# Regrouping the order of work at the start, at the first group's end and around the output rows of a graph layer

## The chip, the cores and the metric

The kernel runs on one core of one Trainium2 chip. The metric is the device time of one execution in microseconds (us), and the median of several executions is what counts. TensorE is called PE here, VectorE DVE, ScalarE ACT, GpSimd POOL and SyncE SP. Each engine works through its own list of instructions in order; semaphores hold an instruction back until others are done.

## The reference

```python
x, adj: (4096, 256) float32, (4096, 4096) int32 of 0 and 1
mask = (adj > 0).astype(x.dtype)
deg = jnp.sum(mask, axis=1, keepdims=True)
agg = mask @ x / jnp.maximum(deg, 1.0)
self_f = x @ W_self + b_self
nb_f = agg @ W_nb + b_nb
combined = jnp.concatenate([self_f, nb_f], axis=-1)
out = combined @ W_comb + b_comb
out = jax.nn.relu(out)
result = _layernorm(x + out, axis=-1)      # each row by its own mean and variance, eps 1e-5
```

## The kernel before, in words

The large product is `mask @ x`. It is done as one level of Strassen's scheme: each pair of blocks gives seven products, called `Q4, Q2, Q1, Q5, Q7, Q3, Q6` in the order in which PE makes them, one PSUM bank `q[...]` each. The result rows are worked in four **groups** (`G` = 4, numbered 0 to 3) and each group's contraction in eight **units** (`U` = 8). Units are counted through, `v = 8 g + u`, so unit 9 is the second unit of group 1.

A unit goes this way. SP loads two tiles of `adj` of 1 MB each into a ring of three buffers (`load_adj`, L236; a load waits for the conversion that empties its buffer). ACT turns each tile into bytes (`convert_half`, L312) in one of four slots of `ring`; a slot is free when PE has finished the unit four before. DVE adds the degrees' counts and makes the sums and differences that the seven products need (`operands`, L482 to L502). PE multiplies: 28 matmuls per unit, four for each product (`product`, L726).

When a group's seven banks are full, ACT copies three of them to SBUF (`copies`, L346), DVE adds up the products into `c_t` (`posts_first` L521 to L527, then `posts_second` L532 to L541), and only then may PE overwrite the banks with the next group: `wait_bank` makes the fifth product of the new group's first unit wait for L532, the sixth for L538 and the seventh for L541. During the next group PE multiplies `c_t` by the folded weight in four steps (`w_pair` j = 0 to 3, L781, one after each of four units). DVE adds each result to `z` (`pre`, L578), then the residual and the row statistics (`residual` L586, `row_stats` L595 and L598). The pair j of `w_pair` uses the same bank `aux` as pair j - 1 and so waits for `pre` of pair j - 1; on DVE that `pre` stands behind `operands` of the sixth, seventh or eighth unit's predecessor (L656 to L660: operands of units 2, 3, 4, then `pre` 0, operands 5, `pre` 1, operands 6, `pre` 2, operands 7, `pre` 3). POOL makes the reciprocal square roots. ACT normalises eight row tiles (`normalise`, L350) and stores them in two transfers of 512 KB (L406): in groups 1 to 3 right behind `copies(g)`, for the group before.

The start is different. PE warms up on zeros (L791), folds `w_self` with the combining weight (`fold`, L704), ACT copies the result to `ws` (L369), and PE makes 13 `z_pair`s (L719, eight hardware matmuls each) ahead of unit 0; `xt` tiles for them come in a ring of three. Meanwhile DVE drains them (`add_z`, L429) and makes sums of `x` (`combine`, L453 to L459). ACT finds a bound of `x` (L330); its maximum is reduced on DVE (L623), turned by PE (L811), reduced again (L626), spread by PE (L813), and becomes `scale` (L630 to L637), which ACT and DVE need to split `x` into two halves of float16 (`split_hi` L321 and L323, `split_lo` L465 and L470).

Of the kernel before, what the change touches and what calls it, by code (L numbers as in the profile page):

```python
# [58 lines left out]
def gnn_layer(nc, adj_t, x_rows, x_t, w_nb, w_self, b_cols, b_comb, out):  # L59
    with ExitStack() as ctx:  # L60
# [6 lines left out]
        def sem(name):  # L67
            return ctx.enter_context(nc.semaphore(name))
# [63 lines left out]
        x_landed = [sem(f"x_landed{c}") for c in range(CHUNKS)]  # L132
        ws_landed = sem("ws_landed")
        wn_landed = sem("wn_landed")
# [87 lines left out]
        def _(sp):  # L222
# [14 lines left out]

            sp.dma_start(ws_in, w_self).then_inc(ws_landed, 16)
            load_xt(0)
# [56 lines left out]
        def _(act):  # L296
# [51 lines left out]
            def normalise(batch, tile, i):  # L348
                act.wait_ge(norm_ready, batch + 1)
                nc.scalar.activation(z[:, tile, :], z[:, tile, :], ACT.Identity,  # L350
                                     bias=shift[:, i:i + 1], scale=r[:, i:i + 1]).then_inc(o_ready, 1)

            def copies(g):
                copy_product(g, 0, Q4)
                copy_product(g, 1, Q1)
                copy_product(g, 2, Q5)
# [10 lines left out]
            nc.scalar.activation(top[:], step_bias[:], ACT.Sigmoid, bias=step_bias[:]).then_inc(table_set, 1)  # L367
            act.wait_ge(ws_product, 1)
            nc.scalar.activation(ws[:], aux[:].rearrange("p (k n) -> p k n", k=KD), ACT.Copy).then_inc(ws_ready, 1)  # L369
            bound(0)  # L370
# [19 lines left out]
            convert(U)  # L390
            convert(U + 1)
            for g in range(G):
                if g > 0:
                    for u in range(2, U):
                        convert(U * g + u)
                if g < G - 1:
                    if g > 0:
                        convert(U * (g + 1))
                        convert(U * (g + 1) + 1)
                copies(g)  # L400
                if g > 0:
                    for b in range(H):
                        for t in range(T):
                            normalise(g - 1, KP * b + T * (g - 1) + t, T * b + t)
                        act.wait_ge(o_ready, 2 * T * (g - 1) + T * (b + 1))
                        act.dma_start(out[b, g - 1], z[:, KP * b + T * (g - 1):KP * b + T * g, :]).then_inc(stored, 16)  # L406
            def store_last(j):
# [16 lines left out]
        def _(dve):  # L424
# [193 lines left out]
            add_z(4)  # L618
            combine(3)
            add_z(5)  # L620
            add_z(6)
            dve.wait_ge(bound_done, CHUNKS)
            nc.vector.tensor_reduce(rm[:], rm8[:], AX.X, ALU.max).then_inc(rm_ready, 1)  # L623
            dve.wait_ge(rm_turned, 1)
            dve.wait_ge(consts_set, 3)
            nc.vector.tensor_reduce(gm[0:1, 0:1], aux[0:1, 0:P], AX.X, ALU.max).then_inc(gm_ready, 1)  # L626
            add_z(7)
            dve.wait_ge(gm_spread, 1)
# [23 lines left out]
            for g in range(G):  # L652
# [47 lines left out]
        def _(pe):  # L700
# [7 lines left out]
            def z_pair(m):  # L708
                c = m // 2
                if m % 2 == 0:  # L710
                    pe.wait_ge(xt_landed[c], 16)
                if m >= AHEAD + 1:
                    pe.wait_ge(z_copied, m - ADDED)
                elif AHEAD > m >= 6:
                    pe.wait_ge(z_drained, m - 5)
                for i in range(2):
                    for k in range(KD):
                        at = k * GROUP + (2 * (m % 2) + i) * P
                        last = nc.tensor.matmul(z_bank(m)[:, i * D:(i + 1) * D], xt[:, c % XT, at:at + P], ws[:, k, :],  # L719
                                                start=(k == 0), stop=(k == KD - 1))  # L720
                last.then_inc(z_done, 1)
# [68 lines left out]
            for _ in range(WARM):  # L790
                nc.tensor.matmul(q[0][:], warm[:, 0:P], warm[:, 0:512], start=True, stop=True)  # L791
            pe.wait_ge(ws_landed, 16)
            fold(aux, ws_in).then_inc(ws_product, 1)
            pe.wait_ge(ws_ready, 1)
            for m in range(AHEAD):
# [10 lines left out]
                if m == 3:  # L806
                    pe.wait_ge(bias_ready, 1)
                if m == 7:
                    pe.wait_ge(rm_ready, 1)
                    pe.wait_ge(ident_set, 1)  # L810
                    nc.tensor.matmul(aux[0:1, 0:P], rm[:, 0:1], ident[:], start=True, stop=True).then_inc(rm_turned, 1)  # L811
                    pe.wait_ge(gm_ready, 1)
                    nc.tensor.matmul(aux[:, 0:2], ones[0:1, 0:P], gm[0:1, 0:2], start=True, stop=True).then_inc(gm_spread, 1)  # L813
# [115 lines left out]
```

## Time and profile before

| what | value |
|---|---|
| median of 3 runs | 280.28 us (279.26 to 282.33) |
| the profiled execution | 280.38 us |
| its span, first to last instruction | 278.3 us |
| mean granted TensorE clock | 0.989 of full speed |
| PE busy | 263.4 us, 95% of the span |
| DVE, ACT busy | 207.2 us (74%), 178.3 us (64%) |
| read from HBM, written | 76.68 MB, 4.19 MB |

The profiled execution lies 0.1 us from the median, and 2.1 us of it lie outside the span. A matmul's row starts somewhat before the one ahead of it ends, so starts, not ends, are to be subtracted from each other.

### The profile page before, as it was taken

What the parts mean: (1) busy time and instruction counts of PE and PEld (TensorE: products, weight loads), DVE (VectorE), ACT (ScalarE), POOL (GpSimd) and SP (SyncE); (2) the same over time, 40 slices, a digit from 0 to 9 for tenths busy, and PEclk for the clock granted to TensorE, in tenths of its full rate; (3) what the DMA queues carried; (4) which work ended last, traced back from release to release, by engine and by line L of the source; (5) the groups of instructions that cost most, each with busy time, mean ns of one, the idle gap of its engine ahead of it and who ended that gap; (6) DMA issues with size and microseconds to landing.
All of it is one profiled execution on the core that took longest, in us unless ns stands there. A gap on an engine that the chain in (4) does not pass through costs nothing.

```text
span 278.3 us, 3439 instructions
## 1 busy us (share of the span) xinstructions
PE 263.4 (95%) x1251; PEld 145.8 (52%) x1251; DVE 207.2 (74%) x424; ACT 178.3 (64%) x149; POOL 13.2 (5%) x31
## 2 busy tenths in 40 slices
PE   7998999999999699999999999999999999899990
PEld 4786853455554235555444455554444545444880
DVE  1089899999974996988839456898595479882783
ACT  2475999988878967444478855745788667405222
POOL 1000000000000000000030000000300000021033
PEclk9999999999999979999999999999999999999998
DMA  7999999988889999888766799998868999000303
GB/s 256 414 415 411 419 395 356 343 329 298 305 334 383 353 380 365 301 305 299 272 233 253 293 353 344 358 313 340 281 267 277 385 324 370 24 2 8 144 18 135
DMA packets 13697, 81.10 MB, mean 291 GB/s; under 512 B 1648, under 2 KB 2032, under 8 KB 5488
## 3 DMA queue, kind: packets, MB, share of 16 engines
q1 hardware_dynamic: 11952, 76.68, 74.2%
q10 hardware_dynamic: 1728, 4.20, 3.9%
q8 instruction: 10, 0.16, 0.2%
q14 instruction: 7, 0.06, 0.1%
HBM read 76.68 MB, written 4.19 MB: 291 GB/s over the span
## 4 chain that ended last, share of the span: by engine, by line
PE 59%; DVE 13%; DMA 12%; ACT 10%; issue 4%; ACTq 1%; POOL 0%; DVEq 0%; POOLq 0%
PE q L726 41%; DMA adj_sb<-adj_t 12%; ACT ring L312 6%; PE aux L781 5%; ACT z L350 3%; PE q L864 2%; PE q L719 2%; PE q L737 2%; PE aux L719 2%; DVE ring L497 2%; DVE z L429 1%; PE q L791 1%; DVE st L470 1%; DVE acc L486 1%; PE aux L704 1%
## 5 line engine op out<-in xcount | busy, mean ns | idle before, releaser
L726 PE MATMUL q<-ring,st 128*128 128x512 fp8e3 x864 | 192.1, 381 | 4.0 <-DVE scratch L532 2.5
L312 ACT ACTIVATE ring<-adj_sb,step_bias 128x2048 uint8<-128x2048 int32 x64 | 126.7, 1998 | 53.1 <-DMA adj_sb<-adj_t 31.4
L726 PEld LDWEIGHTS q<-ring,st 128*128 128x128 f16 x864 | 84.2, 98 | 106.1 <-DVE scratch L532 3.0
L486 DVE TENSOR_TENSOR acc<-acc,ring 128x1024 uint16<-128x1024 uint16 x28 | 19.3, 689 | 23.9 <-ACT ring L312 23.9
L497 DVE TENSOR_TENSOR ring<-ring 128x768 int32<-128x768 int32 x32 | 30.4, 951 | 0.1
L502 DVE TENSOR_TENSOR ring<-ring,neg 128x512 int32<-128x512 int32 x32 | 22.1, 692 | 3.4
L719 PE MATMUL q<-ws,scratch 128*128 128x256 f32 x104 | 23.3, 382 | 0.7 <-ACT ws L369 0.7
L781 PE MATMUL aux<-wn,scratch 128*128 128x256 f32 x96 | 23.0, 382 | 0.6 <-DVE z L578 0.5
L719 PEld LDWEIGHTS q<-ws,scratch 128*128 128x128 f32 x104 | 19.5, 190 | 3.9 <-ACT ws L369 1.1
L781 PEld LDWEIGHTS aux<-wn,scratch 128*128 128x128 f32 x96 | 18.0, 190 | 5.2 <-DVE z L578 2.0
L495 DVE TENSOR_TENSOR acc<-acc,ring 128x1024 uint16<-128x1024 uint16 x28 | 19.1, 683 | 0.0
L346 ACT ACTIVATE scratch<-q 128x512 f32<-128x512 f32 x12 | 6.9, 591 | 15.5 <-PE q L726 15.5
L275 POOL TENSOR_SCALAR ve<-mv 128x8 f32<-128x8 f32 (+2 forms) x6 | 1.4, 240 | 259.9 <-DVE mv L598 259.9
L350 ACT ACTIVATE z<-z,shift,r 128x256 f32<-128x256 f32 x24 | 12.4, 589 | 1.3 <-ACT z L350 1.3
L595 DVE BATCH_NORM_STATS2 stats<-z 128x6 f32<-128x256 f32 x32 | 12.0, 418 | 0.5
L361 ACT ACTIVATE z<-z,shift,r 128x256 f32<-128x256 f32 x7 | 3.9, 593 | 13.0 <-POOL shift L280 12.6
L586 DVE SCALAR_TENSOR_TENSOR z<-z,x_flat 128x512 f32<-128x512 f32 x16 | 11.0, 685 | 0.1
L578 DVE SCALAR_TENSOR_TENSOR z<-aux,rdeg,z 128x256 f32<-128x256 f32 x24 | 10.4, 475 | 0.0
L330 ACT ACTIVATE adj_sb<-x_flat 128x1024 f32<-128x1024 f32 x8 | 8.4, 1055 | 2.9 <-DMA x_flat<-x_rows 2.5
L489 DVE TENSOR_SCALAR neg<-ring 128x512 uint16<-128x512 uint16 x32 | 9.1, 285 | 0.0
L492 DVE TENSOR_SCALAR ring<-ring 128x512 uint16<-128x512 uint16 x32 | 9.1, 285 | 0.0
L323 ACT ACTIVATE st<-comb,scale 128x1280 f16<-128x1280 f32 x5 | 6.8, 1356 | 2.8 <-DVE comb L459 2.8
(89 smaller groups left out, 171.6 us busy)
## 6 DMA issues: line engine op xcount, KB each, us to landing
adj_sb<-adj_t SPq DMA_DIRECT2D x64, 1024.0 KB, 6.9
scratch<-x_t SPq DMA_DIRECT2D x8, 512.0 KB, 8.1
x_flat<-x_rows SPq DMA_DIRECT2D x8, 512.0 KB, 8.9
out<-z ACTq DMA_DIRECT2D x6, 512.0 KB, 2.6
out<-z ACTq DMA_DIRECT2D x3, 256.0 KB, 2.0
ring<-w_self SPq DMA_DIRECT2D x1, 512.0 KB, 3.6
ring<-w_nb SPq DMA_DIRECT2D x1, 512.0 KB, 5.7
bc<-b_comb ACTq DMA_DIRECT2D x1, 128.0 KB, 5.0
```

The costliest lines, as they stand in the source:

```text
L312: nc.scalar.activation(ring[:, v % SLOTS, k, 0:4, :], adj_sb[:, n % ADJ, :, :], ACT.Sigmoid, bias=step_bias[:], scale=STEP).then_inc(conv_ ...
L350: nc.scalar.activation(z[:, tile, :], z[:, tile, :], ACT.Identity, bias=shift[:, i:i + 1], scale=r[:, i:i + 1]).then_inc(o_ready, 1)
L486: nc.vector.tensor_tensor(lanes, lanes, slot[:, :, 2:4, :].bitcast(U16), ALU.add).then_inc(summed, 1)
L495: nc.vector.tensor_tensor(lanes, lanes, slot[:, :, 0:2, :].bitcast(U16), ALU.add).then_inc(summed, 1)
L497: nc.vector.tensor_tensor(slot[:, :, 4:7, :].bitcast(I32), slot[:, :, 0:3, :].bitcast(I32), slot[:, :, NEG22, :].bitcast(I32).unsqueeze(2) ...
L502: nc.vector.tensor_tensor(slot[:, :, 1:3, :].bitcast(I32), slot[:, :, 1:3, :].bitcast(I32), neg11[:].bitcast(I32).unsqueeze(2).to_broadcas ...
L578: nc.vector.scalar_tensor_tensor(out=z[:, at, :], in0=bank[:, i * D:(i + 1) * D], scalar=rdeg[:, 2 * j + i:2 * j + i + 1], in1=z[:, at, :] ...
L586: nc.vector.scalar_tensor_tensor(out=z[:, at:at + 2, :], in0=z[:, at:at + 2, :], scalar=0.0, in1=x_sb[:, j // 2, tile:tile + 2, :], op0=AL ...
L595: nc.vector.bn_stats(stats[:, 2 * j + i, :], z[:, tile0(g, j) + i, :]).then_inc(stats_ready, 1)
L719: last = nc.tensor.matmul(z_bank(m)[:, i * D:(i + 1) * D], xt[:, c % XT, at:at + P], ws[:, k, :], start=(k == 0), stop=(k == KD - 1))
L726: last = nc.tensor.matmul(q[j][:], st[:, u, part, LEFT[j], k, :], ring[:, (U * g + u) % SLOTS, k, RIGHT[j], :].bitcast(F8), start=(u == 0 ...
L781: last = nc.tensor.matmul(bank[:, i * D:(i + 1) * D], c_t[:, c, j // 2, at:at + P], wn[:, c, :], start=(c == 0 and i == 0), stop=(c == KD ...
```

## The change

There are four edits.

1. `w_self` comes in two transfers, each with the half of the rows that one contraction step needs. The fold takes one step as soon as its half has landed, into two banks, and ACT copies the two results one by one; `z_pair` starts with the first.
2. DVE reduces the bound of `x` right behind `add_z(4)`, and `combine(3)` moves behind the scale. PE turns the maximum behind `z_pair(6)` and spreads it behind `z_pair(7)`.
3. At the end of group 0 DVE runs `posts_second(0)` ahead of `operands(9)`; ACT makes the three copies between the two halves of unit 9's conversion.
4. Groups 0 and 1 are normalised one group later, two row tiles behind each of the conversions of units 2 to 5, with a store behind every second pair. Group 2 is normalised where it was.

```diff
-            sp.dma_start(ws_in, w_self).then_inc(ws_landed, 16)
+            for k in range(KD):
+                sp.dma_start(ws_in.rearrange("p (s k) n -> p s k n", k=KD)[:, :, k, :],
+                             w_self.rearrange("p (s k) n -> p s k n", k=KD)[:, :, k, :]).then_inc(ws_landed[k], 16)
...
+            def normalise_pair(g, j):
+                b = j // 2
+                for i in range(2):
+                    normalise(g, tile0(g, j) + i, 2 * j + i)
+                if j % 2 == 1:
+                    act.wait_ge(o_ready, 2 * T * g + T * (b + 1))
+                    act.dma_start(out[b, g], z[:, KP * b + T * g:KP * b + T * (g + 1), :]).then_inc(stored, 16)
...
-            pe.wait_ge(ws_landed, 16)
-            fold(aux, ws_in).then_inc(ws_product, 1)
-            pe.wait_ge(ws_ready, 1)
+            for k in range(KD):
+                pe.wait_ge(ws_landed[k], 16)
+                for a in range(KD):
+                    last = nc.tensor.matmul((aux, q[Q6])[a][:, 0:D], ws_in[:, k, a * P:(a + 1) * P], ws_in[:, KD + k, :],
+                                            start=(k == 0), stop=(k == KD - 1))
+                    if k == KD - 1:
+                        last.then_inc(ws_product, 1)
...
-            act.wait_ge(ws_product, 1)
-            nc.scalar.activation(ws[:], aux[:].rearrange("p (k n) -> p k n", k=KD), ACT.Copy).then_inc(ws_ready, 1)
+            for a in range(KD):
+                act.wait_ge(ws_product, a + 1)
+                nc.scalar.activation(ws[:, a, :], (aux, q[Q6])[a][:, 0:D], ACT.Copy).then_inc(ws_ready, 1)
...
-            convert(U + 1)
             for g in range(G):
                 if g > 0:
                     for u in range(2, U):
                         convert(U * g + u)
+
+                        if g > 1 and u < 2 + T:
+                            normalise_pair(g - 2, u - 2)
...
-                copies(g)
-                if g > 0:
-                    for b in range(H):
-                        for t in range(T):
-                            normalise(g - 1, KP * b + T * (g - 1) + t, T * b + t)
-                        act.wait_ge(o_ready, 2 * T * (g - 1) + T * (b + 1))
-                        act.dma_start(out[b, g - 1], z[:, KP * b + T * (g - 1):KP * b + T * g, :]).then_inc(stored, 16)
+                if g == 0:
+                    convert_half(U + 1, 0)
+                    copies(g)
+                    convert_half(U + 1, 1)
+                else:
+                    copies(g)
+            for j in range(T):
+                normalise_pair(G - 2, j)
...
                 posts_first(g)
-                if g < G - 1:
+                if g == 0:
+                    posts_second(g)
+                    operands(U + 1)
+                elif g < G - 1:
                     operands(U * (g + 1) + 1)
-                if g < G - 1:
                     posts_second(g)
```

PE at the start, from the first fold to the last `z_pair` ahead of unit 0. Before:

```order
2 L704 MATMUL aux<-ring 128x256 x4
3 L719 MATMUL q<-ws,scratch 128x256 x8
4 L704 MATMUL q<-ring 128x256 x4
5 L803 MATMUL q<-ring,comb 128x256 x4
6 L719 MATMUL q<-ws,scratch 128x256 x24
7 L811 MATMUL aux<-ident,rm 1x128
8 L813 MATMUL aux<-gm,ones 128x2
9 L719 MATMUL q<-ws,scratch 128x256 x20
```

Now:

```order
2 L814 MATMUL aux<-ring 128x256
3 L814 MATMUL q<-ring 128x256
4 L814 MATMUL aux<-ring 128x256
5 L814 MATMUL q<-ring 128x256
6 L738 MATMUL q<-ws,scratch 128x256 x8
7 L721 MATMUL q<-ring 128x256 x4
8 L826 MATMUL q<-ring,comb 128x256 x4
9 L738 MATMUL q<-ws,scratch 128x256 x20
10 L834 MATMUL aux<-ident,rm 1x128
11 L738 MATMUL q<-ws,scratch 128x256 x4
12 L837 MATMUL aux<-gm,ones 128x2
13 L738 MATMUL q<-ws,scratch 128x256 x20
```

The two small matmuls of the maximum stood together behind eight `z_pair`s (32 matmuls); now the first stands behind seven and one `z_pair` lies between them.

DVE at the same time, behind `add_z(4)`, the row that reads `q0`. Before:

```order
20 L429 TENSOR_TENSOR z<-q0,bias 128x512
21 L453 TENSOR_TENSOR z<-x_flat 128x256
22 L455 TENSOR_TENSOR z<-x_flat 128x2x2x128
23 L459 TENSOR_TENSOR z<-x_flat 128x512
24 L429 TENSOR_TENSOR z<-q1,bias 128x512
25 L429 TENSOR_TENSOR z<-q2,bias 128x512
26 L623 TENSOR_REDUCE rm<-rm8 128x1
27 L626 TENSOR_REDUCE gm<-aux 1x1
28 L429 TENSOR_TENSOR z<-q3,bias 128x512
29 L630 COPY top<-aux 128x1
```

Now:

```order
20 L444 TENSOR_TENSOR z<-q0,bias 128x512
21 L635 TENSOR_REDUCE rm<-rm8 128x1
22 L444 TENSOR_TENSOR z<-q1,bias 128x512
23 L639 TENSOR_REDUCE gm<-aux 1x1
24 L444 TENSOR_TENSOR z<-q2,bias 128x512
25 L643 COPY top<-aux 128x1
26 L645 TENSOR_SCALAR power<-top 128x1
27 L648 TENSOR_SCALAR unscale<-power 128x1
28 L650 RECIPROCAL scale<-unscale 128x1
29 L468 TENSOR_TENSOR z<-x_flat 128x256
```

The reduction comes four rows earlier on DVE for each of its parts, and the three rows of `combine(3)` (to `z`) now follow the scale.

DVE at the end of group 0, from the last row of `posts_first` on. Before:

```order
121 L527 TENSOR_TENSOR scratch<-scratch 128x512
122 L486 TENSOR_TENSOR acc<-acc,ring 128x1024
123 L489 TENSOR_SCALAR neg11<-ring 128x512
124 L492 TENSOR_SCALAR ring<-ring 128x2x256
125 L495 TENSOR_TENSOR acc<-acc,ring 128x1024
126 L497 TENSOR_TENSOR ring<-ring 128x2x384
127 L502 TENSOR_TENSOR ring<-ring,neg11 128x2x256
128 L532 TENSOR_TENSOR scratch<-scratch,q4 128x512
129 L537 TENSOR_TENSOR scratch<-scratch,q5 128x512
130 L538 TENSOR_TENSOR scratch<-q5,scratch 128x512
131 L541 TENSOR_TENSOR scratch<-scratch,q6 128x512
```

Now:

```order
121 L542 TENSOR_TENSOR scratch<-scratch 128x512
122 L547 TENSOR_TENSOR scratch<-scratch,q4 128x512
123 L552 TENSOR_TENSOR scratch<-scratch,q5 128x512
124 L553 TENSOR_TENSOR scratch<-q5,scratch 128x512
125 L556 TENSOR_TENSOR scratch<-scratch,q6 128x512
126 L501 TENSOR_TENSOR acc<-acc,ring 128x1024
127 L504 TENSOR_SCALAR neg11<-ring 128x512
128 L507 TENSOR_SCALAR ring<-ring 128x2x256
129 L510 TENSOR_TENSOR acc<-acc,ring 128x1024
130 L512 TENSOR_TENSOR ring<-ring 128x2x384
131 L517 TENSOR_TENSOR ring<-ring,neg11 128x2x256
```

The four sums that empty the banks came behind the six rows of unit 9's operands and now come ahead of them.

ACT from the end of group 0 to group 2. Before:

```order
40 L312 ACTIVATE ring<-adj_sb,step_bias 128x2048 x4
41 L346 ACTIVATE scratch<-q 128x512 x3
42 L312 ACTIVATE ring<-adj_sb,step_bias 128x2048 x16
43 L346 ACTIVATE scratch<-q 128x512 x3
44 L350 ACTIVATE z<-z,shift,r 128x256 x4
45 L406 DMA out<-z 128x1024
46 L350 ACTIVATE z<-z,shift,r 128x256 x4
47 L406 DMA out<-z 128x1024
48 L312 ACTIVATE ring<-adj_sb,step_bias 128x2048 x16
```

Now:

```order
41 L314 ACTIVATE ring<-adj_sb,step_bias 128x2048 x3
42 L348 ACTIVATE scratch<-q 128x512 x3
43 L314 ACTIVATE ring<-adj_sb,step_bias 128x2048 x17
44 L348 ACTIVATE scratch<-q 128x512 x3
45 L314 ACTIVATE ring<-adj_sb,step_bias 128x2048 x2
46 L352 ACTIVATE z<-z,shift,r 128x256 x2
47 L314 ACTIVATE ring<-adj_sb,step_bias 128x2048 x2
48 L352 ACTIVATE z<-z,shift,r 128x256 x2
49 L361 DMA out<-z 128x1024
50 L314 ACTIVATE ring<-adj_sb,step_bias 128x2048 x2
51 L352 ACTIVATE z<-z,shift,r 128x256 x2
```

The copies of group 0 come one conversion earlier, and the eight normalised tiles with their two stores no longer stand between the copies of group 1 and the conversion of unit 18.

## Rows read from the trace of the kernel before

**Rows 1.** The page: busy time by engine, PE's granted clock in 40 slices

```profile
PE 263.4 (95%) x1251; PEld 145.8 (52%) x1251; DVE 207.2 (74%) x424; ACT 178.3 (64%) x149; POOL 13.2 (5%) x31
...
PEclk9999999999999979999999999999999999999998
```

**Rows 2.** What PE waited for at the start: us in total, times, longest us

```profile
PE aux L811 <- DVE rm L623: 0.8, 1, 0.8
PE q L719 <- ACT ws L369: 0.7, 1, 0.7
```

**Rows 3.** Timeline of PE, group 0 to 1: start, us, instruction, idle before

```profile
85.34 8.92 PE L726 MATMUL q<-ring,st 128*128 128x512 fp8e3 x40
...
96.76 1.04 PE L726 MATMUL q<-ring,st 128*128 128x512 fp8e3 x4 [2.50 <-DVE scratch L532]
...
107.42 1.89 PE L781 MATMUL aux<-wn,scratch 128*128 128x256 f32 x8
109.15 6.21 PE L726 MATMUL q<-ring,st 128*128 128x512 fp8e3 x28
115.19 1.89 PE L781 MATMUL aux<-wn,scratch 128*128 128x256 f32 x8
```

**Rows 4.** Windows, 97.96 to 107.59: busy time of each engine, PE's clock, DMA share, GB/s

```profile
97.96:107.59 9.63, 9.63 (x37) 4.22 (x38) 8.50 (x17) 6.01 (x3) 0.00 (x0) 0.82 1.00 390
```

**Rows 5.** Timeline of DVE and ACT, group 0 to 1

```profile
87.56 2.00 ACT L312 ACTIVATE ring<-adj_sb,step_bias 128x2048 uint8<-128x2048 int32 x1 [0.59 <-DMA adj_sb<-adj_t]
89.47 1.55 ACT L346 ACTIVATE scratch<-q 128x512 f32<-128x512 f32 x3
...
92.75 0.69 DVE L486 TENSOR_TENSOR acc<-acc,ring 128x1024 uint16<-128x1024 uint16 x1
...
96.02 0.68 DVE L532 TENSOR_TENSOR scratch<-scratch,q 128x512 f32<-128x512 f32 x1
...
104.08 2.00 ACT L312 ACTIVATE ring<-adj_sb,step_bias 128x2048 uint8<-128x2048 int32 x1 [0.49 <-DMA adj_sb<-adj_t]
```

**Rows 6.** Timeline of ACT, groups 2 and 3

```profile
146.31 2.06 ACT L350 ACTIVATE z<-z,shift,r 128x256 f32<-128x256 f32 x4
...
151.36 5.79 ACT L312 ACTIVATE ring<-adj_sb,step_bias 128x2048 uint8<-128x2048 int32 x3 [0.48 <-ACT z L350]
...
207.38 5.79 ACT L312 ACTIVATE ring<-adj_sb,step_bias 128x2048 uint8<-128x2048 int32 x3 [0.47 <-ACT z L350]
214.39 2.00 ACT L312 ACTIVATE ring<-adj_sb,step_bias 128x2048 uint8<-128x2048 int32 x1 [1.22 <-DMA adj_sb<-adj_t]
...
232.51 2.00 ACT L312 ACTIVATE ring<-adj_sb,step_bias 128x2048 uint8<-128x2048 int32 x1 [0.63 <-DMA adj_sb<-adj_t]
```

**Rows 7.** Timeline of PE, groups 2 and 3

```profile
164.61 6.21 PE L726 MATMUL q<-ring,st 128*128 128x512 fp8e3 x28
170.92 1.99 PE L781 MATMUL aux<-wn,scratch 128*128 128x256 f32 x8
...
227.33 1.99 PE L781 MATMUL aux<-wn,scratch 128*128 128x256 f32 x8 [0.47 <-DVE z L578]
...
237.96 2.76 PE L726 MATMUL q<-ring,st 128*128 128x512 fp8e3 x12 [0.87 <-DVE ring L502]
```

**Rows 8.** DMA queues: packets, MB, share of 16 engines over the span

```profile
q1 hardware_dynamic: 11952, 76.68, 74.2%
q10 hardware_dynamic: 1728, 4.20, 3.9%
```

**Rows 9.** Windows around the stores of group 1's turn, columns as in Rows 4

```profile
140.00:153.00 13.00, 13.00 (x69) 5.99 (x68) 8.75 (x16) 10.01 (x14) 2.08 (x3) 1.00 0.63 245
...
160.00:187.00 27.00, 26.89 (x124) 14.16 (x122) 20.27 (x45) 16.09 (x9) 0.00 (x0) 1.00 0.97 343
```

**Rows 10.** Timeline of DVE and PE at the start

```profile
29.36 0.69 DVE L429 TENSOR_TENSOR z<-q,bias 128x512 f32<-128x512 f32 x1 [1.16 <-PE q L719]
...
42.82 0.39 PE L726 MATMUL q<-ring,st 128*128 128x512 fp8e3 x1 [0.43 <-DVE ring L502]
```

More of the change, by code:

```diff
@@ L132, in gnn_layer @@
         x_landed = [sem(f"x_landed{c}") for c in range(CHUNKS)]
-        ws_landed = sem("ws_landed")
+        ws_landed = [sem(f"ws_landed{k}") for k in range(KD)]
         wn_landed = sem("wn_landed")
@@ L618, in _ @@
             add_z(4)
-            combine(3)
-            add_z(5)
-            add_z(6)
             dve.wait_ge(bound_done, CHUNKS)
             nc.vector.tensor_reduce(rm[:], rm8[:], AX.X, ALU.max).then_inc(rm_ready, 1)
+            add_z(5)
             dve.wait_ge(rm_turned, 1)
@@ L626, in _ @@
             nc.vector.tensor_reduce(gm[0:1, 0:1], aux[0:1, 0:P], AX.X, ALU.max).then_inc(gm_ready, 1)
-            add_z(7)
+            add_z(6)
             dve.wait_ge(gm_spread, 1)
@@ L637, in _ @@
             nc.vector.reciprocal(scale[:], unscale[:]).then_inc(scale_ready, 1)
+            combine(3)
+            add_z(7)
             add_z(8)
@@ L715, in z_pair @@
                     pe.wait_ge(z_drained, m - 5)
-                for i in range(2):
-                    for k in range(KD):
+                for k in range(KD):
+                    if m == 0:
+                        pe.wait_ge(ws_ready, k + 1)
+                    for i in range(2):
                         at = k * GROUP + (2 * (m % 2) + i) * P
                         last = nc.tensor.matmul(z_bank(m)[:, i * D:(i + 1) * D], xt[:, c % XT, at:at + P], ws[:, k, :],
-                                                start=(k == 0), stop=(k == KD - 1))
+                                                start=(k == 0 and i == 0), stop=(k == KD - 1 and i == 1))
                 last.then_inc(z_done, 1)
@@ L791, in _ @@
                 nc.tensor.matmul(q[0][:], warm[:, 0:P], warm[:, 0:512], start=True, stop=True)
-            pe.wait_ge(ws_landed, 16)
-            fold(aux, ws_in).then_inc(ws_product, 1)
-            pe.wait_ge(ws_ready, 1)
+            for k in range(KD):
+                pe.wait_ge(ws_landed[k], 16)
[4 more added lines that the diff above has]
+                        last.then_inc(ws_product, 1)
             for m in range(AHEAD):
@@ L807, in _ @@
                     pe.wait_ge(bias_ready, 1)
-                if m == 7:
+                if m == 6:
                     pe.wait_ge(rm_ready, 1)
@@ L811, in _ @@
                     nc.tensor.matmul(aux[0:1, 0:P], rm[:, 0:1], ident[:], start=True, stop=True).then_inc(rm_turned, 1)
+                if m == 7:
                     pe.wait_ge(gm_ready, 1)
```

## The prediction

> **What bounds the kernel now.** I read the page first: PE is busy for 263.4 of 278.3 us, and its granted clock is at the upper of its two levels (2.4 GHz) in all of 40 slices but the last, where the work has ended, and the fifteenth, about 97 to 104 us [rows 1]. So PE sets the end nearly everywhere, and a change pays where it takes away idle time of PE or that dip, and nowhere else. The list of PE's waits then gives the small ones of the start: 0.8 us for the row maximum, 0.7 us for the copy of the folded weight [rows 2]. The timeline shows the large one. In the first unit of group 1 the fifth product waits 2.50 us for L532, the sum that empties its bank, and from 97.96 us to 107.59 us the mean granted clock is 0.82 of full speed [rows 3, 4].
>
> The price of that place is best taken from starts. From 85.34 us, the second product of unit 7, to 107.42 us, the first `w_pair` of group 1, PE makes 80 matmuls in 22.08 us (40, 4 and then 36 more) [rows 3]. Undisturbed, 28 of them take 115.19 - 109.15 = 6.04 us, 0.2157 us each [rows 3], so 80 take 17.26 us. The difference is **4.82 us**: 2.5 us of waiting, 0.16 us for the next bank, some 1.9 us of matmuls at the lower level (1.2 GHz), and the rest edges.
>
> Behind it PE waits in group 3, and there the loads of `adj` stand behind the wait. The second `w_pair` waits 0.47 us for `pre`, and at 237.96 us PE has stood 0.87 us for unit 30's operands [rows 7]. Conversions of ACT come every (232.51 - 214.39) / 6 = 3.02 us there, held by the loads [rows 6], which is 347 GB/s for tiles of 1.05 MB; in group 2 the DMA engines have a share of 0.97 [rows 9] and the second `w_pair` comes 170.92 - 164.61 = 6.31 us after its unit's start where 6.04 us would do [rows 7]. PE needs a pair of tiles every 7.77 us with a `w_pair` and every 6.04 us without one, so this stretch has little to give.
>
> **Edit 3, the sums ahead of unit 9's operands.** Before, unit 9's second conversion ran from 87.56 us, the copies began at 89.47 us, `posts_first` was done by 92.75 us, then `operands(9)` took 96.02 - 92.75 = 3.27 us, and only then came L532 [rows 5]. Unit 7's products end every 0.86 us from 85.34 us: the second at 86.2 us, the third (Q1) at 87.1, the fourth (Q5) at 87.9 us, the last at 90.5 us. With the copies between the halves, the last copy ends near 88.6 us. `posts_first` can start at 87.7 us behind the reciprocal and is done near 90.3 us; `posts_second` (four sums of 0.6 us, two of them with 0.2 us of semaphore) runs to 93.0 us. PE asks for the fifth bank 4 x 0.86 us after 90.6 us, at 94.1 us, and it is free at 91.0 us. So L532, L538 and L541 are all in time. What is late next: `operands(9)` now runs from 93.0 us to 96.3 us, and PE wants it at 90.6 + 6.04 = 96.7 us. It fits, with 0.4 us to spare. With no stall of 2.5 us the clock should not fall either; stalls of 0.4 to 0.9 us elsewhere cost no level [rows 1, 2, 7]. This edit takes away the 4.82 us at this place.
>
> It does not keep all of it. Unit 9's second conversion is put off from 87.56 to about 88.7 us, and with it the load into its buffer; three buffers pass that on at a reduced size. The `w_pair` 1 of group 1 needs `pre` 0, which stands on DVE behind `operands(12)`. Unit 12's last conversion ran 104.08 to 106.08 us behind its load [rows 5]; its operands and `pre` 0 take 3.27 + 0.87 us, so the bank is free at 110.3 us at the best and 111.3 us if the load comes 1 us later. PE, 4.82 us earlier, wants it at 115.19 - 4.82 = 110.4 us. From both ends: nothing is lost, or 1.5 us with the later load and PE's earlier start; I take **0.6 us lost**, nearer the case where the delay is passed on half.
>
> **Edits 1 and 2, the start.** The copy of 512 columns for which PE waited 0.7 us [rows 2] is cut in two, and the first half runs beside the last fold matmul, so about 0.6 us of PE go. The price is one more DMA issue on SP, ahead of every load; the warm-up matmuls cover the second half of `w_self`. The wait for the maximum (0.8 us [rows 2]) goes too, with the shorter one behind it, since it is reduced four rows earlier and a `z_pair` lies between. But PE is not what ends the start. Unit 1's matmuls start at 42.82 us and wait 0.43 us for DVE [rows 10], so DVE's chain decides. Of that chain, the edits take away the 1.16 us for which `add_z(8)` waited for PE [rows 10] and add a wait of 0.5 to 0.9 us for the spread maximum; the chain's beginning moves 0.6 us forward with the fold. PE's own last `z_pair` hangs on a load which DMA engines at full share bring. I take **0.7 us**, between nothing (the DMA decides) and 1.2 us (0.6 of the fold and all of the 1.16, less the new wait).
>
> **Edit 4, the rows two by two.** In group 2's beginning ACT was busy with rows and stores until 151.36 us, in group 3's until 207.38 us [rows 6]. The slot that the next conversion needs is free when PE is done with the sixth unit, four matmuls before the group's end: 150.1 and 206.1 us. So the conversions start 1.2 us earlier. Then a pair of row tiles stands behind units 18 and 26, 2.06 / 2 = 1.03 us of ACT [rows 6], which gives it back for the fourth tile and those behind it; later pairs lie in ACT's waits for loads, such as 1.22 and 0.63 us [rows 6]. What counts is the stores. They ran where the DMA engines had a share of 0.63, with full buffers; now each falls into a stretch with 0.97 [rows 9]. The stores' queue used 3.9% of 278.3 us for 4.20 MB [rows 8], 10.9 us, so a store of 0.52 MB takes 1.36 us of all engines. Two of them lie ahead of unit 30's operands.
> Bounds for a group: if stores cost the loads nothing, the 1.2 us are gained where PE waits (0.27 us at the second `w_pair` [rows 7] and less at the third, 0.6 us at the most, in group 2; 1.2 of 0.47 + 0.87 us in group 3); if they cost in full, 2 x 1.36 - 1.2 = 1.5 us are lost. I take +0.2 us in group 2, where `w_pair` 3 has over 1 us of slack, and +0.5 us in group 3, nearer to the full price than to none, since the engines are at 0.97: **+0.7 us** together, between -1.8 and +3.0 us.
>
> The Trainium skill speaks against this edit: "DMA: Bandwidth & Descriptors", section "Issuing engines are not separate DMA queues", says that transfers issued by ScalarE and SyncE run on the same 16 engines and interleave. By that rule the stores cost in full, +3.0 us instead of +0.7 us; that is the first rival. The trace of before can't show it, because its stores ran beside full buffers.
>
> **The sum.** 280.38 - 4.82 + 0.6 - 0.7 + 0.7 = **276.2 us**, by the profiled execution, which lies 0.1 us from the median. The end, from 242 us on, is the same list of work.
>
> **The rivals.**
> - *Stores in full.* Both groups lose 1.5 us, and the stall ahead of unit 30 grows from 0.87 to about 2.4 us; at 2.50 us the clock fell and cost 1.9 us [rows 3, 4]. Then 280.38 - 4.82 + 0.6 - 0.7 + 3.0 + 1.9 = 280.4 us, no gain at all. For it: the share of 0.97. Against it: a share of 1.00 went with 390 GB/s elsewhere [rows 4], so 0.97 at 343 GB/s [rows 9] need not be all that the engines can move.
> - *Stores for nothing.* Writes pass beside the reads; 275.5 - 1.8 = 273.7 us, and 273.1 us if group 1 loses nothing either.
> - *The loads pull group 1 back.* The 0.6 us become 2.5 us, 1.5 us at `w_pair` 1 and 1.0 us at `w_pair` 2, if every load from unit 11 to 13 comes 1 us later and nothing is caught up between. 278.1 us. For it: ACT waited for loads ahead of 87.56 us and of 104.08 us [rows 5], and the DMA share was 1.00 [rows 4]. Against it: once PE is ahead, a unit lasts 7.77 us and two tiles 5.4 us at 390 GB/s [rows 3, 4], so the delay must shrink.
> - *Slower.* Long stalls with a fall of the clock in both groups 2 and 3: pairs of rows delay each load's issue as well (1.03 us twice per group). 280.4 + 1.9 for the second fall + 1.1 = 283.4 us. It decides once PE stands longer than some value between 0.87 us (no fall [rows 7]) and 2.50 us (a fall [rows 3]) in group 2 as well, which before had 0.27 us [rows 7].
>
> **How the numbers follow.** The forecast case 0.55, with 274.7 to 277.8 us as its own range; stores in full 0.14; stores for nothing 0.15; group 1 pulled back 0.12; slower 0.04. The range for 8 in 10 reaches into the rivals from 273.4 to 279.4 us. A measurement of this kernel can tell about 1%, 2.8 us. Faster by more than that (under 277.5 us) are nearly all of the forecast case, stores for nothing and a part of the third: 0.68. Slower by more than that: 0.03. The rest, 0.29, is no change.
>
> **What would show each step.** No wait of PE for the sum that reads `q4`, the granted clock at 1 around 98 to 102 us and 17.3 us for the 80 matmuls: edit 3 right. PE's wait at the second `w_pair` of group 1 up to 1 us: the give-back. Unit 1's matmuls starting near 42.1 us: the start. In groups 2 and 3: conversions still every 3.0 us or slower, and PE's stall ahead of unit 30's operands, 1 to 2 us in the forecast, 2.4 us by the rival. The prediction is wrong if the stall at the first bank is only moved to `operands(9)`, or if the clock falls at another place.

## The result, and the profile after

The changed kernel takes 279.0 us (276.43 to 280.92, 17 runs), the kernel before beside it 280.37 us (278.55 to 283.6, 17 runs): a ratio of 0.9943, 95% interval 0.992 to 0.9966. That is 1.6 us less, where 4.1 us less were forecast; the time lies in the range and in the "no change" of the chances. The ratios here and below leave out executions in a slower state, the medians and ranges hold them, and the profiles of e7 and e10 are of such slower executions. The profiled execution took 277.92 us, 2.46 us less than that of before.

The page, with the rows that answer to [rows 1, 8]:

```profile
PE 262.5 (95%) x1251; PEld 146.6 (53%) x1251; DVE 207.1 (75%) x424; ACT 178.1 (65%) x150; POOL 13.7 (5%) x31
...
PEclk9799999999999999999999999999999999999997
...
q1 hardware_dynamic: 12352, 76.68, 73.2%
```

The dip of the clock at the fifteenth slice is gone; there is a new one in the second, from 7 to 14 us. The bytes loaded are the same, in 400 more packets. PE's waits (answering to [rows 2]):

```profile
PE q L738 <- DMA scratch<-x_t: 2.6, 2, 2.0
```

Both waits of [rows 2] are gone, and so is that for L532; in their place PE waits 2.6 us for `x_t`. PE's timeline at five places shows where the time went:

```profile
8.90 5.39 PE L738 MATMUL q<-ws,scratch 128*128 128x256 f32 x16 [2.04 <-DMA scratch<-x_t]
...
38.89 9.30 PE L745 MATMUL q<-ring,st 128*128 128x512 fp8e3 x41
...
87.75 17.43 PE L745 MATMUL q<-ring,st 128*128 128x512 fp8e3 x80
105.01 1.89 PE L800 MATMUL aux<-wn,scratch 128*128 128x256 f32 x8
...
121.46 1.99 PE L800 MATMUL aux<-wn,scratch 128*128 128x256 f32 x8 [0.75 <-DVE z L593]
...
161.48 1.89 PE L800 MATMUL aux<-wn,scratch 128*128 128x256 f32 x8
...
216.93 1.89 PE L800 MATMUL aux<-wn,scratch 128*128 128x256 f32 x8
...
235.41 2.76 PE L745 MATMUL q<-ring,st 128*128 128x512 fp8e3 x12 [1.05 <-DVE ring L517]
```

The same places of before, besides those of [rows 3, 7]: PE's first `z_pair`s, unit 0, and the first `w_pair`s of groups 2 and 3.

```profile
7.98 3.72 PE L719 MATMUL q<-ws,scratch 128*128 128x256 f32 x16 [0.69 <-ACT ws L369]
...
36.18 6.21 PE L726 MATMUL q<-ring,st 128*128 128x512 fp8e3 x28
...
162.88 1.89 PE L781 MATMUL aux<-wn,scratch 128*128 128x256 f32 x8
...
218.93 1.89 PE L781 MATMUL aux<-wn,scratch 128*128 128x256 f32 x8
```

Subtracting starts gives the change stage by stage:

| from one place to the next | lead of the changed kernel at its end | change in the stage | forecast |
|---|---|---|---|
| start to 85.34 / 87.75 us | -2.41 | +2.41 | -0.7 |
| the 80 matmuls across the groups' border | 2.41 | -4.82 | -4.82 |
| group 1 and its end, to 162.88 / 161.48 us | 1.40 | +1.01 | +0.6 |
| group 2 to 218.93 / 216.93 us | 2.00 | -0.60 | } +0.7 |
| group 3 to unit 30, 237.96 / 235.41 us | 2.55 | -0.55 | } |

Edit 3 brought at its place exactly what was forecast (22.08 us became 105.01 - 87.75 = 17.26 us). The window of [rows 4] now:

```profile
97.96:107.59 9.63, 9.63 (x46) 5.07 (x45) 7.12 (x13) 7.74 (x5) 0.00 (x0) 1.00 0.98 402
```

The clock is full. But in these two executions the start costs 3.1 us more than forecast, and edit 4, which should have cost 0.7 us, goes with a gain of 1.15 us in groups 2 and 3.

One profile is one execution, and the mean granted clock, which is on record for all of them, shows how far it speaks for the others. Of the 17 executions of the changed kernel the profiled one has the lowest (0.987); 12 have 0.992 to 0.997. So a fall as that of the second slice is not the rule, and yet the median lies 1.1 us above the profiled execution; where the others lose this, no profile shows. Of the 51 executions of the kernel before that ran beside the experiments, 28 have a mean clock of 0.986 to 0.989 and a median of 280.8 us, and 23 have 0.991 to 0.996 and a median of 279.4 us. The profiled one (0.989) belongs to the first group. So the 4.82 us, with their fallen clock, seem to be the price of the place in little more than half of the executions.

### The profile page after: what moved, and what is told of

It is laid out like the page before. It is cut to its first block, busy times and chain, and to the rows that moved or that the text cites. A ratio compares the mean times of both kernels' runs of the same rounds, so it can differ in the third digit from the quotient of the medians.

```text
span 275.8 us, 3441 instructions
## 1 busy us (share of the span) xinstructions
PE 262.5 (95%) x1251; PEld 146.6 (53%) x1251; DVE 207.1 (75%) x424; ACT 178.1 (65%) x150; POOL 13.7 (5%) x31
## 4 chain that ended last, share of the span: by engine, by line
PE 49%; DVE 19%; DMA 17%; ACT 9%; issue 4%; SPq 0%; POOL 0%; DVEq 0%; POOLq 0%; ACTq 0%
PE q L745 32%; DMA adj_sb<-adj_t 14%; ACT ring L314 8%; PE q L738 6%; PE aux L800 4%; DVE st L485 3%; DVE ring L512 3%; PE q L888 3%; DMA scratch<-x_t 2%; PE q L756 2%; DVE st L480 2%; DVE acc L501 2%; DVE acc L510 2%; DVE comb L470 1%; DVE comb L474 1%
## 5 line engine op out<-in xcount | busy, mean ns | idle before, releaser
L745 PE MATMUL q<-ring,st 128*128 128x512 fp8e3 x864 | 189.9, 379 | 1.2 <-DVE ring L517 1.0
L738 PE MATMUL q<-ws,scratch 128*128 128x256 f32 x104 | 25.6, 403 | 2.7 <-DMA scratch<-x_t 2.6
L738 PEld LDWEIGHTS q<-ws,scratch 128*128 128x128 f32 x104 | 20.6, 202 | 7.1 <-DMA scratch<-x_t 4.0
```

Source lines behind the costliest of these rows:

```text
L745: last = nc.tensor.matmul(q[j][:], st[:, u, part, LEFT[j], k, :], ring[:, (U * g + u) % SLOTS, k, RIGHT[j], :].bitcast(F8), start=(u == 0 ...
```

## The experiments

Twelve kernels, each measured beside the kernel before (median 280.27 us for e1 to e4, 280.62 us for e5 to e8, 280.20 us for e9 to e12). Where two experiments are compared, the difference is that of their ratios to before; 0.001 is 0.28 us. The diffs are shortened; `...` marks what is left out.

**e1: the whole change, but `w_self` in one transfer.** The fold in two banks and the two copies stay.

```diff
-            for k in range(KD):
-                sp.dma_start(ws_in.rearrange("p (s k) n -> p s k n", k=KD)[:, :, k, :],
-                             w_self.rearrange("p (s k) n -> p s k n", k=KD)[:, :, k, :]).then_inc(ws_landed[k], 16)
+            sp.dma_start(ws_in, w_self).then_inc(ws_landed[0], 16)
...
-                pe.wait_ge(ws_landed[k], 16)
+                if k == 0:
+                    pe.wait_ge(ws_landed[0], 16)
```

> The changed kernel with w_self in one transfer again, the rest of edit 1 kept. Theory A (the two transfers of short pieces hold up every load behind them): the first z_pair starts near 7.4 us instead of 8.90 us, the clock stays at its upper level from there on, unit 0 starts near 36 us instead of 38.9 us, and the time is 2.5 to 3.3 us under the changed kernel, about 276.0 us. Theory B (the late xt load is chance, or comes of the order of the fold): as the changed kernel, within 0.8 us of 279.0 us. Theory C (the start doesn't matter, since DVE's chain ends it anyway): the first z_pair is early but the time falls by less than 1 us.

276.89 us (276.75 to 277.42), ratio 0.9881 (0.9856 to 0.9907): 1.7 us faster than the whole change. PE's timeline:

```profile
7.07 3.69 PE L736 MATMUL q<-ws,scratch 128*128 128x256 f32 x16
...
26.67 9.56 PE L736 MATMUL q<-ws,scratch 128*128 128x256 f32 x40 [1.18 <-DMA scratch<-x_t]
36.07 12.14 PE L743 MATMUL q<-ring,st 128*128 128x512 fp8e3 x55
...
120.10 1.99 PE L798 MATMUL aux<-wn,scratch 128*128 128x256 f32 x8 [1.74 <-DVE z L591]
```

The first `z_pair` starts 1.83 us earlier than with two transfers and 0.91 us earlier than in the profile of before; against e3, e4, e5, e8, e9 and e12, which have the same start there (7.22 to 7.50 us), it is 0.15 to 0.43 us. Yet unit 0 starts at 36.07 us, where it did before (36.18 us): the lead is waited out for `x_t`. Theory A has its signs right (an early first `z_pair`, a full clock, unit 0 near 36 us) and its gain of 2.5 to 3.3 us too large.

**e2: the kernel before with edit 1 alone** (its diff is edit 1 of the change).

> The kernel before with edit 1 alone. Theory A: slower than before by 2 to 3 us, about 282.8 us, with the first z_pair near 8.9 us and a granted clock under 0.9 between 10 and 20 us. Theory B: 0 to 0.7 us faster than before, 279.9 us. Theory C: within 0.5 us of before.

281.18 us (12 runs), ratio 1.0037 (1.0007 to 1.0067): 1.0 us slower than before. PE's timeline:

```profile
8.47 3.72 PE L724 MATMUL q<-ws,scratch 128*128 128x256 f32 x16 [2.07 <-DMA scratch<-x_t]
...
37.05 9.26 PE L731 MATMUL q<-ring,st 128*128 128x512 fp8e3 x41
...
97.55 1.04 PE L731 MATMUL q<-ring,st 128*128 128x512 fp8e3 x4 [2.50 <-DVE scratch L535]
98.75 7.94 PE L731 MATMUL q<-ring,st 128*128 128x512 fp8e3 x36 [0.16 <-DVE scratch L541]
```

Here 2.07 us of waiting for `x_t` cost no level of the clock (16 matmuls in 3.72 us, not 5.39 us), and the 2.50 us in front of unit 9 cost none either (36 matmuls in 7.94 us). So unit 0 is late by 0.87 us only, and Theory A's 2 to 3 us were too much; a loss there is, since the interval lies above 1. In the profiled execution of the changed kernel the fallen clock adds 5.39 - 3.72 = 1.67 us to it.

**e3: the kernel before with edit 3 alone; e4: with edit 4 alone** (diffs as in the change).

> The kernel before with edit 3 alone (the sums ahead of unit 9's operands, the copies between the halves of its conversion). By the prediction: the 80 matmuls to the first w_pair take 17.3 us instead of 22.1 us, up to 1.5 us is given back at w_pair 1 or 2, and the time falls by 3.5 to 4.8 us, about 276.2 us. Rival, that the gain of this edit is smaller than the profile says because later loads pull the rest back: it falls by 1 to 2.5 us, about 278.5 us.

> The kernel before with edit 4 alone (rows and stores of groups 0 and 1 two by two among the conversions one group later). By the prediction's forecast +0.7 us, by its rival of stores that cost in full +3 to +5 us (283.4 us or more), by the rival of stores for nothing -1.8 us (278.5 us). The trace of the changed kernel, in which group 2 has lost its 0.6 us of waits and group 3 has 1.05 us instead of 1.3 us left, speaks for -1 us, 279.3 us.

e3: 277.42 us (6 runs), ratio 0.991 (0.9884 to 0.9936), 2.5 us less. The 80 matmuls take 102.37 - 84.86 = 17.51 us; then 0.50 us of waiting comes at `w_pair` 1 of group 1, and 1.82 us at unit 30 where it was 0.87 us [rows 7]. PE's lead over before is 107.42 - 102.37 = 5.05 us behind the 80 matmuls and 237.96 - 234.81 = 3.15 us at unit 30. So the edit works at its place, but the time falls as the rival of e3 has it (1 to 2.5 us), and by less than the 4.82 - 0.6 = 4.2 us of the prediction.

e4: 278.62 us (6 runs), ratio 0.9932 (0.9906 to 0.9958), 1.9 us less; the stall of 2.49 us in front of unit 9 is there, group 2 has no wait of PE, unit 30 waits 1.28 us. The forecast had this edit cost 0.7 us; the time is that of *Stores for nothing* (278.5 us).

**e5: edits 3 and 4, the start as before.**

> The kernel before with edits 3 and 4, without edits 1 and 2. If edits 1 and 2 gain nothing even with one transfer of w_self (the loads of xt end the start anyway), it is as the changed kernel with one transfer, 276.9 us, within 0.8 us. If they gain the 0.7 us of the prediction, it is 277.6 us or more. If edits 3 and 4 simply add up (2.5 and 1.9 us), it is 276.0 us.

277.92 us (276.84 to 281.89, 6 runs), ratio 0.9894 (0.9845 to 0.9943), 3.0 us less. Alone the two bring 2.5 + 1.9 us, so about 1.4 us are lost to each other (as much as half the width of e5's interval). Against e1 it is 0.4 us slower, within the intervals, so edits 1 and 2 bring nothing that can be told even with one transfer. PE's waits show what takes them back, in group 1, group 2 and at unit 30:

```profile
119.85 2.00 PE L794 MATMUL aux<-wn,scratch 128*128 128x256 f32 x8 [1.71 <-DVE z L589]
...
176.44 2.00 PE L794 MATMUL aux<-wn,scratch 128*128 128x256 f32 x8 [0.87 <-DVE z L589]
...
234.91 2.77 PE L739 MATMUL q<-ring,st 128*128 128x512 fp8e3 x12 [1.01 <-DVE ring L513]
```

**e6: the whole change, two transfers, but each partition's share of one is a single piece of 2 KB** (`w_self` is laid out in that order in memory). **e7: one transfer, but in pieces of 1 KB**, four to a partition, landing in an idle buffer of `adj`.

```diff
 e6
...
-                sp.dma_start(ws_in.rearrange("p (s k) n -> p s k n", k=KD)[:, :, k, :],
-                             w_self.rearrange("p (s k) n -> p s k n", k=KD)[:, :, k, :]).then_inc(ws_landed[k], 16)
+                sp.dma_start(ws_in[:, 2 * k:2 * k + 2, :], w_self[:, 2 * k:2 * k + 2, :]).then_inc(ws_landed[k], 16)
...
 e7
...
-        ws_in = w_in[:, 0:1024].rearrange("p (k n) -> p k n", k=2 * KD)
+        ws_in = adj_sb[:, 1].bitcast(F32)[:, :, 0:D]
...
```

> The changed kernel with w_self still in two transfers, each laid out so that a partition's part is one piece of 2 KB instead of two of 1 KB. Theory A1 (the short pieces are what holds up the loads): as with one transfer, 276.9 us, first z_pair by 7.6 us. Theory A2 (the second transfer itself, with its issue time on SP, is what holds them up): as the changed kernel, 279 us, first z_pair at 8.5 us or later.

> The changed kernel with one transfer of w_self that lands with gaps in an idle buffer, so that it has four pieces of 1 KB per partition. Theory A1 (short pieces): about as slow as the changed kernel, 278.5 to 279 us, with first z_pair after 8 us. Theory A2 (second transfer): 276.9 us, first z_pair by 7.6 us.

e6: 278.07 us (6 runs), ratio 0.9895 (0.9849 to 0.9942). e7: 277.75 us (6 runs), ratio 0.9892 (0.9851 to 0.9932). Both are as e5, whose start is that of before (0.9894). SP's timeline, before, after and e6:

```profile
0.79 0.38 SPq L238 DMA_DIRECT2D ring<-w_self  x1
1.23 0.42 SPq L229 DMA_DIRECT2D scratch<-x_t  x1
```

```profile
0.79 1.30 SPq L239 DMA_DIRECT2D ring<-w_self  x2
2.14 0.59 SPq L229 DMA_DIRECT2D scratch<-x_t  x1
```

```profile
0.79 0.83 SPq L239 DMA_DIRECT2D ring<-w_self  x2
1.67 0.42 SPq L229 DMA_DIRECT2D scratch<-x_t  x1
```

And the chain of work, start and duration of the first `x_t`, after and e6:

```profile
2.14 6.72 DMA scratch<-x_t
```

```profile
1.67 5.40 DMA scratch<-x_t
```

Two issues of 2 KB pieces take 0.83 us, two of 1 KB pieces 1.30 us, and the transfer behind them takes 6.72 us to land instead of 5.40 us. In e6 PE waits 0.67 us for it, without a fall, and unit 0 starts at 36.12 us. So neither the second transfer (e6) nor the short pieces (e7) alone can be told from no loss, while both together lose 1.7 us. The intervals of e6 and e7 also touch that of the changed kernel (0.992 to 0.9966), so a part of the loss in each is not excluded.

**e8: e5, and on DVE each `pre` one `operands` earlier.**

```diff
-                    for u in range(2, 5):
+                    for u in range(2, 4):
                         operands(U * g + u)
                     for j in range(3):
                         pre(g - 1, j, aux)
-                        operands(U * g + 5 + j)
+                        operands(U * g + 4 + j)
...
                     pre(g - 1, 3, aux)
+                    operands(U * g + 7)
```

> Edits 3 and 4, and on DVE each pre one operands earlier (pre 0 behind the operands of unit 3 of a group instead of unit 4). Theory: what group 1 gives back after edit 3 is PE waiting at w_pair for a pre that stands behind operands whose loads are late, not for operands themselves. Then the waits at w_pair in groups 1 and 3 go, and the time falls by 1 to 2 us against edits 3 and 4, to about 275.5 us. Rival: PE would wait for the operands a little later instead, and the time is the same within 0.5 us; or DVE, which now waits for w_pair ahead of operands, is late itself and it is slower.

279.45 us (12 runs), ratio 0.9985 (0.9957 to 1.0012), 2.6 us slower than e5, though all waits at `w_pair`s are gone in groups 1 to 3. Its timeline of PE and then of DVE in group 3:

```profile
228.69 1.89 PE L795 MATMUL aux<-wn,scratch 128*128 128x256 f32 x8
234.82 5.30 PE L740 MATMUL q<-ring,st 128*128 128x512 fp8e3 x12 [4.24 <-DVE ring L513]
```

```profile
230.62 0.88 DVE L589 SCALAR_TENSOR_TENSOR z<-aux,rdeg,z 128x256 f32<-128x256 f32 x2 [2.02 <-PE aux L795]
231.41 0.68 DVE L497 TENSOR_TENSOR acc<-acc,ring 128x1024 uint16<-128x1024 uint16 x1
```

PE is 3.3 us ahead of e5 at 228.69 us (there 232.00 us) and loses all of it: `operands(30)` (L497) stands behind `pre` 2 (L589), which waits 2.02 us for PE, while unit 30's tiles were converted by 227.6 us. Behind 4.24 us of idle the clock falls: 5.30 us for 12 matmuls instead of 2.76 us.

**e9: e8, but unit 30's operands ahead of `pre` 2 in group 3.**

```diff
                     for j in range(3):
+                        if g == G - 1 and j == 2:
+                            operands(U * g + 6)
                         pre(g - 1, j, aux)
-                        operands(U * g + 4 + j)
+                        if g < G - 1 or j < 2:
+                            operands(U * g + 4 + j)
```

> The kernel before with edits 3 and 4, and on VectorE's queue each `pre` one `operands` earlier in groups 1 and 2 and for `w_pair` 0 and 1 of group 3, but `operands` of unit 30 ahead of `pre` 2 there. e5 (277.9 us) waits 1.71 us at a `w_pair` of group 1, 0.87 in group 2 and 1.01 us at unit 30's operands; e8 (279.5 us) has none of the first two but 4.24 us at unit 30 and a fallen clock behind it. Theory 'order on VectorE's queue': both sets of waits are a matter of which of two ready steps stands first; then all go but a part of the last: 277.9 - 1.7 - 0.9 = 275.3, and down to 274.3 if unit 30's goes too. Rival 'the loads of the last x_t block decide': units 30's operands cannot be ready before about 234.8 us whatever the order; then what is gained before is waited out at unit 30 and the time is 277 to 278, with an idle of 3 us or more ahead of unit 30's first 12 matmuls.

274.86 us (274.24 to 276.84, 6 runs), ratio 0.9823 (0.9784 to 0.9861): 5.0 us less than before and 2.0 us less than e5, as the difference of their ratios has it, with intervals that just overlap (their medians are 3.1 us apart). PE's timeline:

```profile
117.67 1.89 PE L798 MATMUL aux<-wn,scratch 128*128 128x256 f32 x8
...
173.13 1.89 PE L798 MATMUL aux<-wn,scratch 128*128 128x256 f32 x8
...
231.81 2.76 PE L743 MATMUL q<-ring,st 128*128 128x512 fp8e3 x12 [1.34 <-DVE ring L513]
```

The `w_pair`s that waited 1.71 and 0.87 us start 2.18 and 3.31 us earlier, and unit 30 starts 3.10 us earlier. The theory "order on DVE's queue" holds; the rival, that loads fix unit 30 at 234.8 us, falls.

**e10: e5 with the stores of groups 0 and 1 (512 KB each) behind the `copies` of the group in which their rows are normalised,** where before had its own stores.

```diff
-                if j % 2 == 1:
+                if j % 2 == 1 and g == G - 2:
...
+                if g > 1:
+                    for b in range(H):
+                        act.wait_ge(o_ready, 2 * T * (g - 2) + T * (b + 1))
+                        act.dma_start(out[b, g - 2], z[:, KP * b + T * (g - 2):KP * b + T * (g - 1), :]).then_inc(stored, 16)
```

> The kernel before with edits 3 and 4 (e5, 277.9 us), but all stores of groups 0 and 1 issued behind the last pair's copies, when the loads of the stage are through; the rows are still normalised two by two. Theory 'stores beside loads cost TensorE nothing': within 0.8 us of e5, 277.1 to 278.7. Rival 'stores in full' (each 256 KB store delays the load behind it by its own transfer time): 1 to 3 us faster than e5, 274.9 to 276.9, with the waits at group 2's and 3's w_pairs gone. A third: the late stores meet the next group's loads and it is slower by 1 us or more.

276.99 us (273.56 to 279.03, 6 runs), ratio 0.9848 (0.9794 to 0.9903), 0.0046 or 1.3 us below e5, with intervals that overlap: it does not separate "stores beside loads cost nothing" from a price of about 1 us. The windows from 160 to 180 us of before, after and e3 show what the share of the engines says:

```profile
160.00:180.00 20.00, 19.89 (x92) 10.61 (x90) 13.41 (x28) 12.14 (x8) 0.00 (x0) 1.00 0.97 348
```

```profile
160.00:180.00 20.00, 20.00 (x94) 11.29 (x93) 13.82 (x30) 15.01 (x11) 0.00 (x0) 1.00 0.99 376
```

```profile
160.00:180.00 20.00, 19.84 (x92) 10.23 (x91) 14.86 (x34) 14.01 (x7) 0.00 (x0) 1.00 0.98 381
```

Before moves 348 GB/s at a share of 0.97 with loads alone, and the changed kernel 376 GB/s at 0.99 with both stores. But e3, with loads alone as well, moves 381 GB/s at 0.98. So a share of 0.97 was not the most that the engines can move; that the stores themselves took nothing from the loads is not shown by it.

**e11: e1 with e9's order on DVE.** The diff is that of e8 and e9 together, on the kernel of e1.

> The changed kernel with w_self in one transfer again (e1, 276.9 us) and VectorE's order of e9. By 'order on VectorE's queue': e1's waits are 1.74 us at w_pair 2 of group 1 and 1.32 at unit 30; so 276.9 - 1.7 = 275.2, down to 274.3; as e9 within 0.7. By 'the loads of the last x_t block decide': 276.5 to 277.3, with the idle ahead of unit 30 grown to 3 us.

274.35 us (274.19 to 275.08, 6 runs), ratio 0.9799 (0.9767 to 0.9832): the fastest, 5.6 us below before and 4.0 us below the changed kernel by the ratios. Against e1, which differs by the order on DVE alone, it is 2.3 us, and here the two intervals do not meet.

**e12: the kernel before with edit 2 alone.**

> The kernel before with edit 2 alone (the maximum reduced behind the fifth `add_z`, turned behind z pair 6, spread behind pair 7). The prediction gave edits 1 and 2 together 0.7 us less at the start: if edit 2 brings its part, 0.3 to 0.7 us faster than before. Theory 'the loads of x_t decide where unit 0 starts': within 0.3 us of before, unit 0 at 36.0 to 36.3 us in the profile as in all kernels without the short pieces, and the stall of 2.5 us in front of unit 9 still there.

280.76 us (12 runs), ratio 0.9998 (0.9958 to 1.0038): nothing that can be told. The waits for the maximum are gone, and what comes is a wait for `x_t` and unit 0 at the old place:

```profile
26.81 9.54 PE L719 MATMUL q<-ws,scratch 128*128 128x256 f32 x40 [1.01 <-DMA scratch<-x_t]
36.18 24.59 PE L726 MATMUL q<-ring,st 128*128 128x512 fp8e3 x112
```

## Why the prediction was wrong

**The step that failed is "Edits 1 and 2, the start"**: "I take 0.7 us, between nothing (the DMA decides) and 1.2 us". The profiled execution shows +2.41 us there, and e2 and e1 show the loss in the medians: edit 1 alone costs 1.0 us, and without the second transfer the whole change is 1.7 us faster, which is most of the 2.5 us that are missing (4.1 forecast, 1.6 measured). Two things were wrong in it.
- *The gain.* None can be told. With edit 2 alone (e12), with neither edit (e3, e4, e5) and with both but one transfer (e1), unit 0 starts from 36.01 to 36.26 us; what PE saves it waits for `x_t`. The prediction named this ("the DMA decides") and did not take it, although the DMA engines had a share of 1.02 at 418 GB/s from 20 to 36 us.
- *The price.* "The price is one more DMA issue on SP" was named, set at nothing and given no bound on the side of a loss. It measured 0.91 us of later issue for `x_t` (2.14 instead of 1.23 us), and the load itself took longer to land as well: 6.72 us against 5.40 us in e6. Of the +2.41 us of the profiled execution 1.67 us are a clock that fell behind a wait of 2.04 us; by their mean clocks most executions do not have that fall, so it is not what the 1.7 us of e1 consist of.

**Edit 4** was mis-sized, in sign too: +0.7 us forecast, -1.9 us measured alone (e4), and -0.4 us beside edit 3 (e5 against e3, within their intervals). The price of the stores was "nearer to the full price than to none, since the engines are at 0.97". ACT's timeline, before and after, at the twelfth conversion that follows the turn to group 2:

```profile
182.40 2.00 ACT L312 ACTIVATE ring<-adj_sb,step_bias 128x2048 uint8<-128x2048 int32 x1 [0.46 <-DMA adj_sb<-adj_t]
```

```profile
148.79 3.90 ACT L314 ACTIVATE ring<-adj_sb,step_bias 128x2048 uint8<-128x2048 int32 x2 [3.78 <-PE q L745]
...
180.88 2.00 ACT L314 ACTIVATE ring<-adj_sb,step_bias 128x2048 uint8<-128x2048 int32 x1 [1.15 <-DMA adj_sb<-adj_t]
```

After, the stretch begins 151.36 - 148.79 = 2.57 us earlier [rows 6], and the twelfth conversion is 1.52 us earlier; between them the lead goes up and down from 1.5 to 3.3 us. So two stores and four pairs of rows cost the conversions 1.05 us at the most, against the 2.7 us that two stores cost in full, and ACT keeps enough lead for PE to wait nowhere in group 2. The rival *Stores for nothing* was nearest (e4), though e10 leaves room for a price of about 1 us. The Trainium skill, "DMA: Bandwidth & Descriptors", section "Issuing engines are not separate DMA queues", says that both queues share the engines; the 1.05 us do not contradict that, but a share of 0.97 did not mean that no more bytes fit (e3 moved 381 GB/s at 0.98).

**Edit 3** was right at its place: no wait for the sums, `operands(9)` in time, a full clock, and in the profiles 4.82 us to the hundredth. In the medians it was mis-sized too: 2.5 us alone (e3) against 4.2 us. One part is that many executions of before seem not to have the fallen clock, which one profile could not tell. Another is the share given back, which was in the right direction and too small, and which the prediction sought in group 1 alone, while in e3 PE's lead falls by another 1.06 us in group 3, from 4.21 to 3.15 us. In group 1 it was 1.01 us in the changed kernel against 0.6 us, 25.67 - 23.31 = 2.36 us in e1, where PE comes 2.7 us earlier (from 102.30 to the `w_pair` at 127.97 us; three undisturbed steps of 7.77 us make 23.31). The earlier PE is, the more it waits: the late start hid a part of this. The mechanism was named (a `pre` behind `operands`) but read as a matter of the loads. e9 shows that it is one of order: with the same loads the waits go. DVE in e5 shows the place:

```profile
109.18 0.87 DVE L589 SCALAR_TENSOR_TENSOR z<-aux,rdeg,z 128x256 f32<-128x256 f32 x2
112.92 0.69 DVE L497 TENSOR_TENSOR acc<-acc,ring 128x1024 uint16<-128x1024 uint16 x1 [2.88 <-ACT ring L312]
...
118.92 0.87 DVE L589 SCALAR_TENSOR_TENSOR z<-aux,rdeg,z 128x256 f32<-128x256 f32 x2
```

The second `pre` could run when PE's `w_pair` of 110.10 us is done, near 112 us. It runs at 118.92 us, behind `operands` of a unit whose conversion it waits for, and the next `w_pair` waits for the bank. Between the two also stand the residual, the row statistics and a sum with the bias, from 116.21 to 118.92 us. These 2.71 us are longer than the wait of 1.71 us, so to move them alone might do as well; no run tried that.

**The sum.** Put in as profiled: 280.38 + 2.41 - 4.82 + 1.01 - 1.15 = 277.83 us, against 277.92 us of that execution; the median is 1.1 us longer. Without the two transfers the kernel (e1, 276.89 us) lies 0.7 us from the forecast, but by luck: a gain of edit 4 stands in for a gain at the start that is not there and for what edit 3 gives back.

**Open.** Why the short pieces need the second transfer as well to cost anything measurable: e7's issue took 0.65 us and `x_t` was issued at 1.49 us, 0.26 us late, which may simply be too little to see. And where the changed kernel's median execution loses the 1.1 us by which it is longer than the profiled one, with a higher mean clock.

## What to carry to other kernels

Price an added transfer at the head of a queue by what is issued behind it and by the size of its pieces, and give it a bound on the side of a loss. When an engine's large stall goes, read its next waits for order before blaming the loads: a drain that frees a bank should not stand behind a step that waits for later data, but which of two ready steps is first depends on the place, as unit 30 shows. A high share of the DMA engines is not a proof that no more bytes fit; look at the GB/s that other kernels reach at the same share. And take a gain from a fallen clock with the mean clock of many executions beside it.

## What the runs showed of the hardware

- A stall of about 2.5 us does not always lower TensorE's clock. At the same place, in front of unit 9, it fell in before, e4 and e12 (40 matmuls in 10.5 to 10.7 us) and not in e2 (36 in 7.94 us); at the start 2.04 us ended in a fall (after) and 2.07 us did not (e2). So the value between 0.87 and 2.50 us that the prediction sought is not a single one. Behind 4.24 us (e8) it fell, and the mean clock is 0.981 to 0.986 in all 12 executions of e8. The Trainium skill, "TensorE: Matmul & The Clock Gate", section "What's actually happening", says of the start of a kernel that the point of the transition varies with where the first matmul falls in the gate's own timing. It does not say it of stalls; these pairs would fit.
- Issuing the first load of the queue took 0.36 to 0.38 us with one piece of 4 KB to a partition (before, e1) and 0.65 us with four pieces of 1 KB (e7). From 4 to 6 us the engines moved 284 GB/s after, at a share of 0.91, and 286 GB/s at 0.95 in e2; before it was 391 GB/s at 1.05.
